# An AdaLN block with routed experts on one core: first batch alone in front, deeper expert pipeline, earlier output sums

### Which function is being tuned?

```python
mod = (silu(c) @ wmod).reshape(8, 6, 1, 256)
sa, ca, ga, sb, cb, gb = (mod[:, j] for j in range(6))
ga, gb = (sign(g) * maximum(abs(g), 0.25) for g in (ga, gb))
h = layernorm(x) * (1 + ca) + sa
K, V = split(h @ W.T)
x = x + ga * (h + softmax(causal(h @ K.T)) @ V)
h = layernorm(x) * (1 + cb) + sb
scores = sigmoid(h @ gate_weight.T)           # 32 experts in 8 groups
chosen = top 6 of (scores + bias) within the 4 best groups
w = 2.5 * scores[chosen] / sum(scores[chosen])
routed = sum over chosen e of w_e * (silu(h @ gu_e[:128].T) * (h @ gu_e[128:].T)) @ dn_e.T
shared = (silu(h @ sg.T) * (h @ su.T)) @ sd.T
out = x + gb * (routed + shared)
```

### What was edited?

The first batch of x is loaded ahead of the modulation weights and gets its statistics alone; the second follows behind. The products for the second layer norm's modulation come after the first keys and values, and the load of the experts' first weights waits for them. On TensorE, turn_hidden runs three blocks behind instead of two and down four instead of three, with turn_hidden ahead of up; the eight expert numbers of a turn come in one register load. Output tiles use four buffers instead of two; both loads of a turn are issued at block 1 instead of at blocks 3 and 6, the sums are spread over six blocks, and the two stores stand in two block slots. A seventh batch (four tiles) is summed that way behind the last block, so four tiles instead of eight are left for the end. For the last batch, the choice of experts comes before the shared expert's gating on VectorE.

```diff
-        rows = [sb(f"rows{p}", [P, NT, ROW]) for p in (0, 1)]
+        late = sb("late", [P, 2 * NT * ROW + KI * S])
+        rows = [late[:, NT * ROW * p:NT * ROW * (p + 1)].rearrange("p (t r) -> p t r", t=NT) for p in (0, 1)]
+        sh = late[:, 2 * NT * ROW:].rearrange("p (k s) -> p k s", k=KI)
...
+        total = [routing[:, D * j:D * (j + 1)] for j in range(NT)]
...
+        YT = NT
...
+        LEFT = NT * (SUMMED + 1)
...
+        ROWS_OF = TOP_K * D
+        yt_early = [shared[:], ga_all[:, 2:8, :].rearrange("p b d -> p (b d)"), late[:, 0:ROWS_OF],
+                    late[:, ROWS_OF:2 * ROWS_OF]]
...
+            load_x = lambda b: sp.dma_start(xs[:, NT * b:NT * (b + 1), :], x[b].rearrange("(t p) d -> p t d", p=P))
+            load_x(0).then_inc(x_loaded[0], 16)
             sp.dma_start(wmod_s[:, :, 0:2 * D], pieces(wmod)[:, :, 0:2 * D]).then_inc(wmod_first, 16)
-            for b in range(2):
-                sp.dma_start(xs[:, NT * b:NT * (b + 1), :],
-                             x[b].rearrange("(t p) d -> p t d", p=P)).then_inc(x_loaded[b], 16)
             sp.dma_start(wT_s, pieces(wT)).then_inc(w_loaded, 16)
             sp.dma_start(wmod_s[:, :, 2 * D:], pieces(wmod)[:, :, 2 * D:]).then_inc(wmod_rest, 16)
+            load_x(1).then_inc(x_loaded[1], 16)
...
+            sp.wait_ge(modT_mm, 2)
...
             def load_tile(b, half, k):
-                if k not in (3, 6):
+                if k != 1:
                     return
-                j = (3, 6).index(k)
-                if j == 0:
-                    for n in range(XG):
-                        sp.wait_ge(y_scattered[n], 16 * (HALF_TURNS * b + half + FIRST_SUM - 2))
-                        apart(sp)
-                sp.wait_ge(tile_free[j], HALF_TURNS * b + half + 1)
-                apart(sp)
-                sp.dma_start(yt_early[j], outputs_of(NT * b + TILES * half + j)).then_inc(tile_loaded[j], 16)
+                for n in range(XG):
+                    sp.wait_ge(y_scattered[n], 16 * (HALF_TURNS * b + half + FIRST_SUM - 2))
+                    apart(sp)
+                for j in range(TILES * half, TILES * (half + 1)):
+                    sp.wait_ge(tile_summed, NT * b + j + 1)
+                    apart(sp)
+                    sp.dma_start(yt_early[j], outputs_of(NT * b + j)).then_inc(tile_loaded[j], 16)
             run_blocks(sp, [load_rows], [0], PAD_TURN, first_rows_of_turn, last_rows_and_table, in_turn=load_tile)
+            for n in range(XG):
+                sp.wait_ge(y_scattered[n], 16 * (done_by(SUMMED) // XG))
+            for j in range(NT):
+                sp.wait_ge(tile_summed, NT * SUMMED + j + 1)
+                sp.dma_start(yt_early[j], outputs_of(NT * SUMMED + j)).then_inc(tile_loaded[j], 16)
...
-            turned_modulation(SB)
-            turned_modulation(CB).then_inc(modT_mm, 1)
-            pe.wait_ge(w_loaded, 16 * 3)
+            pe.wait_ge(w_loaded, 16)
...
             def front(b, m, p):
                 keys(b)
                 values(b)
+                turned_modulation(SB)
+                turned_modulation(CB).then_inc(modT_mm, 1)
+                pe.wait_ge(w_loaded, 16 * 3)
...
+            DEEP = 4
             expert_reg = [pe.alloc_register(f"expert{n}") for n in range(XG)]
-            def load_expert(i, q, n, at):
-                pe.reg_load(expert_reg[n], expert_row[0:1, bass.ds(i, 1)])
+            turn_ago = [pe.alloc_register(f"expert_ago{n}") for n in range(DEEP)]
+            def experts_of_turn(q):
+                if not (isinstance(q, int) and q == 0):
+                    for j in range(DEEP):
+                        pe.reg_mov(turn_ago[j], expert_reg[XG - DEEP + j])
+                if not (isinstance(q, int) and q == BLOCKS // XG):
+                    pe.reg_load(expert_reg, expert_row[0:1, bass.ds(q * XG, XG)])
+            def expert_of(at):
+                reg = expert_reg[at] if at >= 0 else turn_ago[DEEP + at]
+                return pe.snap(reg, min_val=0, max_val=E - 1)
...
-            run_blocks(pe, [turn_rows, up, load_expert, turn_hidden, down], [0, 1, 0, 2, 3], HEAD,
+            run_blocks(pe, [turn_rows, turn_hidden, up, down], [0, 3, 1, 4], HEAD, experts_of_turn,
...
-                if k == XG - 1:
-                    for j in range(TILES):
-                        act.wait_ge(out_ready, NT * b + (TILES * half + j + 1))
-                        apart(act)
-                        store_tile(act, NT * b + (TILES * half + j))
-            run_blocks(act, [copy_rows, silu, copy_hidden, copy_out], [0, 1, 2, 3], 1, in_turn=store_sums)
+                if k >= XG - TILES:
+                    j = k - (XG - TILES)
+                    act.wait_ge(out_ready, NT * b + (TILES * half + j + 1))
+                    apart(act)
+                    store_tile(act, NT * b + (TILES * half + j))
+            run_blocks(act, [copy_out, copy_rows, copy_hidden, silu], [5, 0, 3, 1], 1, in_turn=store_sums)
+            for j in range(NT):
+                act.wait_ge(out_ready, NT * SUMMED + j + 1)
+                store_tile(act, NT * SUMMED + j)
...
+                if at:
+                    dve.wait_ge(sums_ahead, 1)
+                    apart(dve)
+                    link(v.bn_aggr(mv[:, at, :], st[:, at, :]))
...
             def front(b, m, p):
-                turned_modulation(1)
...
+                turned_modulation(1)
...
-            for q in (0, 1):
-                dve.wait_ge(x_loaded[q], 16)
-                apart(dve)
+            dve.wait_ge(x_loaded[0], 16)
+            statistics(0, [0])
+            turned_modulation(0)
+            dve.wait_ge(x_loaded[1], 16)
             sum_ahead(1)
-            statistics(0, [0, 1])
-            turned_modulation(0)
+            statistics(1, [1], at=NT)
             run_batches(dve, front, attention)
...
-            choose_groups(B - 1, lambda: share(B - 1, 0))
+            choose_groups(B - 1)
+            choose_experts(B - 1, (B - 1) % 2)
+            share(B - 1, 0)
             share(B - 1, 1, to=4)
-            choose_experts(B - 1, (B - 1) % 2)
             dve.wait_ge(table_loaded, 1)
-            for j in range(TILES):
-                dve.sem_inc(tile_free[j], 1)
-            expert_reg = [dve.alloc_register(f"dve_expert{n}") for n in range(XG)]
-            def load_expert(i, q, n, at):
-                dve.reg_load(expert_reg[n], expert_row[0:1, bass.ds(i, 1)])
+            dve.sem_inc(tile_summed, NT)
+            expert = {}
+            def experts_of_turn(q):
+                _, regs = nc.values_load_multi_w_load_instructions(
+                    expert_row[0:1, bass.ds(q * XG, XG)], (mybir.EngineType.DVE,), min_val=0, max_val=E - 1,
+                    skip_runtime_bounds_check_because="an entry's number modulo E")
+                expert.update(enumerate(regs))
...
+            def halve(b, j):
+                dve.wait_ge(tile_loaded[j], 16 * (b + 1))
+                apart(dve)
+                some = TOP_K // 2 * D
+                v.tensor_tensor(yt_early[j][:, 0:some], yt_early[j][:, 0:some], yt_early[j][:, some:2 * some], ALU.add
+                                ).then_inc(tile_halved, 1)
+            def pair_up(b, j):
+                dve.wait_ge(tile_halved, NT * b + j + 1)
+                apart(dve)
+                v.tensor_tensor(yt_early[j][:, 0:D], yt_early[j][:, 0:D], yt_early[j][:, D:2 * D], ALU.add
+                                ).then_inc(tile_paired, 1)
+            def finish(b, j):
+                dve.wait_ge(tile_paired, NT * b + j + 1)
+                apart(dve)
+                v.tensor_tensor(total[j], yt_early[j][:, 0:D], yt_early[j][:, 2 * D:3 * D], ALU.add
+                                ).then_inc(tile_summed, 1)
+            def gate_tile(b, j):
+                dve.wait_ge(tile_summed, NT * (b + 1) + j + 1)
+                apart(dve)
+                v.tensor_tensor(total[j], total[j], tile_of(gb_all, 0, b), ALU.mult).then_inc(tile_gated, 1)
+            def add_tile(b, j):
+                dve.wait_ge(tile_gated, NT * b + j + 1)
+                apart(dve)
+                tile = tile_of(xs, 0, NT * b + j)
+                v.tensor_tensor(tile, tile, total[j], ALU.add).then_inc(out_ready, 1)
             def sum_tiles(b, half, k):
...
+                one, two = TILES * half, TILES * half + 1
                 if k == 0:
-                    halve(0)
+                    halve(b, one)
                 elif k == 1:
-                    pair(0)
-                    finish(0)
+                    halve(b, two)
                 elif k == 2:
-                    halve(1)
+                    pair_up(b, one)
+                    pair_up(b, two)
                 elif k == 3:
-                    gate(0)
-                    pair(1)
+                    finish(b, one)
+                    finish(b, two)
                 elif k == 4:
-                    add_x(0)
-                    finish(1)
+                    gate_tile(b, one)
```

(122 more changed lines are left out.)

### What did one profiled run look like?

How to read it: one execution, slowest core, us unless ns; L and a number is a source line. 1 busy time by engine, 2 the same in 40 slices (tenths; PEclk the granted TensorE clock), 3 DMA queues, 4 the chain that set the end, 5 groups by cost and what they waited for, 6 DMA issues and landing times.

```text
span 774.9 us, 19494 instructions
## 1 busy us (share of the span) xinstructions
PE 699.7 (90%) x3422; PEld 520.7 (67%) x3423; DVE 415.1 (54%) x1471; ACT 380.9 (49%) x1179; POOL 415.5 (54%) x437
## 2 busy tenths in 40 slices
PE   2989999999999996899999999999998999898947
PEld 2666766666666654576678878888766666676736
DVE  3257685868586897445433223323455555555525
ACT  2354444343534542245566666666555555555520
POOL 1000757475757575746677776565545454555530
PEclk9999999999999998799999999999999999999989
DMA  5598223232323235746576876565777887777627
GB/s 165 174 361 274 106 90 121 82 121 86 118 85 122 89 121 189 257 129 207 181 257 223 270 235 197 166 182 171 236 240 251 267 270 244 218 249 242 189 107 287
DMA packets 85195, 146.78 MB, mean 189 GB/s; under 512 B 13827, under 2 KB 67485, under 8 KB 84896
## 3 DMA queue, kind: packets, MB, share of 16 engines
q1 hardware_dynamic: 60576, 87.02, 36.0%
q0 software_dynamic: 19968, 55.09, 19.3%
q10 hardware_dynamic: 4608, 4.20, 1.6%
HBM read 81.85 MB, written 68.59 MB: 194 GB/s over the span
## 4 chain that ended last, share of the span: by engine, by line
PE 45%; DVE 20%; DMA 12%; issue 8%; ACT 3%; DVEq 3%; SPq 1%; ACTq 0%; POOL 0%; POOLq 0%
PE bank L841 15%; DMA ga_all<-y_dram 10%; PE bank L874 9%; PE bank L680 4%; PE bank L830 4%; PE bank L647 3%; PE bank L853 2%; PE bank L885 2%; PE bank L804 2%; DVE h2T L1444 2%; DVE dn_s L1347 2%; ACT dn_s L900 1%; DVE dn_s L1350 1%; DMA y_dram<-h,place 1%; DVE th L1221 1%
## 5 line engine op out<-in xcount | busy, mean ns | idle before, releaser
L584 POOL DMA_INDIRECT y_dram<-h,place x224 | 222.6, 994 | 166.5 <-ACT h L1045 60.7
L555 POOL DMA_INDIRECT sorted_dram<-rows,pos x192 | 189.5, 987 | 166.0 <-issue 129.3
L841 PE MATMUL bank<-gu_s,V 128*128 x896 | 231.8, 381 | 6.1 <-ACT V L1025 6.1
L841 PEld LDWEIGHTS bank<-gu_s,V 128*128 128x128 f32 x896 | 152.8, 190 | 20.5 <-issue 8.9
L874 PE MATMUL bank<-dn_s,h2T 128*128 x448 | 141.5, 398 | 0.1
L1045 ACT COPY h<-bank 128x256 f32<-128x256 f32 x224 | 83.7, 374 | 69.0 <-PE bank L874 68.4
L1031 ACT ACTIVATE h2T<-bank 128x128 f32<-128x128 f32 x224 | 62.2, 278 | 69.1 <-PE bank L841 67.8
L1025 ACT COPY V<-bank 128x256 f32<-128x256 f32 x224 | 84.9, 379 | 16.3 <-PE bank L841 10.4
L874 PEld LDWEIGHTS bank<-dn_s,h2T 128*128 128x128 f32 x448 | 67.5, 190 | 24.0 <-issue 5.9
L853 PE MATMUL bank<-ident,h2T 128*128 128x128 f32 x224 | 63.5, 283 | 18.7 <-DVE h2T L1444 18.0
L1037 ACT COPY h2T<-bank 128x128 f32<-128x128 f32 x224 | 58.7, 262 | 19.5 <-PE bank L853 19.2
(11 more groups left out here) (183 smaller groups left out, 982.4 us busy)
## 6 DMA issues: line engine op xcount, KB each, us to landing
hT<-sorted_dram SPq DMA_DIRECT2D x84, 152.0 KB
KT<-sorted_dram SPq DMA_DIRECT2D x84, 152.0 KB
shared<-y_dram SPq DMA_DIRECT2D x12, 768.0 KB
ga_all<-y_dram SPq DMA_DIRECT2D x12, 768.0 KB
gu_s<-guT SPq DMA_DIRECT2D x2, 4096.0 KB, 28.3
gu_s<-y_dram SPq DMA_DIRECT2D x8, 768.0 KB, 9.2
sorted_dram<-pad SPq DMA_DIRECT2D x33, 152.0 KB
V<-sorted_dram SPq DMA_DIRECT2D x28, 152.0 KB
```

Of the source, the lines that this page charges most:

```text
L555: g.indirect_dma_start(out=sorted_dram[:, :], out_offset=bass.IndirectOffsetOnAxis(ap=pos[p][:, t, j:j + 1].bitcast(U32), axis=0), in_=row ...
L584: g.indirect_dma_start(out=y_dram[:, :], out_offset=bass.IndirectOffsetOnAxis(ap=dest[n][:, 0:1].bitcast(U32), axis=0), in_=yb[n], in_offs ...
L841: last = mm(bank[2 + n % 2][:, 0:2 * I], xgT[n % 2][:, P * k:P * (k + 1)], gu_s[:, k, bass.ds(e, 1), :].rearrange("p a n -> p (a n)"), sta ...
```

### What were the times without the change?

| | |
|---|---|
| time, median of 3 runs | 778.59 us (776.38 to 785.39) |
| profiled execution | 776.7 us, span 774.9 us |
| TensorE matmul busy | 699.7 us, 90% of the span |
| TensorE weight load busy | 520.7 us, 67% |
| GpSimd busy | 415.5 us, 54% |
| VectorE busy | 415.1 us, 54% |
| ScalarE busy | 380.9 us, 49% |
| DMA, mean over the span | 189 GB/s |

### Faster or slower?

Faster: a run takes 5.4% less time than it did.

The changed kernel takes 737.32 us (median of 4, 736.13 to 738.4) against 777.62 us (median of 4, 776.38 to 785.39): a ratio of 0.9456, 95% interval 0.943 to 0.9482, about 40 us less. The profiled execution took 737.66 us, its span is 735.9 us.

What follows compares the result with a forecast made beforehand. The prediction took TensorE as running dry once a turn behind VectorE's wait for the second output tile. Its sum was 778.6 - 20 (turns) - 7 (tail) - 5 (front) - 3 (choice of experts) = about 743 us, range 726 to 760.

Steps and rivals of the forecast that it cites:

- The turns with sums: Expert part: early tile loads remove VectorE's wait before the second tile; 15.9 to 14.2 us a turn, minus 20 us.
- What does not come back: Turns with sums: busy DMA and 1.5 MB ahead of row loads keep a turn at 14.2 us, not 13.2.
- The register load: Expert blocks: reading a turn's eight expert numbers in one load is worth nothing, TensorE being already saturated with it.
- The deeper pipeline: Expert part: putting down and turn_hidden one step later adds 1 us at the end.
- Front and choice of experts: Kernel start: one x batch first and turned products moved, minus 5 us; choosing experts before shared gating, minus 3 us.
- Tail: Kernel end: four last loads and 32 matmuls instead of eight and 64, minus 8 us, plus 1 for the pipeline.
- Slower, the other side: Turns with sums: paired tile loads delay row loads, 17.8 us a turn, ending near 787 us; slower given 0.04.

### Why was the prediction right, and where a step of it failed?

The forecast was 743 us (726 to 760), faster; measured were 737.32 us. The main cause of the 40 us is that in the eleven turns with sums TensorE stops at most once a turn instead of twice: 15.90 us a turn became 14.32 us, 17 us of the 39 by which the profiled span fell. Before, it stopped for VectorE behind the second tile and for ScalarE behind its two stores; early tile loads took the first stop away, the deeper pipeline the second, and a wait for row loads is new. The rest of the 39 us is 7 us ahead of the expert part, 8 us in the turns without sums and 6 us at the end. That the total came within 6 us of the forecast is partly luck, since steps of it were wrong in both directions.

- **The turns with sums: nearly right in size, incomplete in mechanism.** The forecast had one loss per turn, VectorE standing about 7 us before the second tile, and took a turn from 15.9 to 14.2 us by issuing the tile loads earlier. The 7 us in the chain of waits are the time that the load took; VectorE stood 13.8 us in ten such waits, 1.4 us each, and TensorE waited 9.4 us for VectorE's products in these turns. With the tile loads issued late again, and the deeper pipeline kept, TensorE waited 10.1 us for VectorE and none for rows; the profiled turn was 14.39 us and the kernel took 743.8 us. So the early loads did remove that wait, but exchanged it for one of about the same length, 9.3 us for row loads. A second loss was not seen: once a turn ScalarE issued both stores back to back, and its next copy came late for TensorE (5.5 us in eleven waits). A block's step there took 2.76 us where 1.63 us is undisturbed, about 1.1 us a turn or 12 us in all. With the shallow pipeline and single register loads put back, the two steps at the stores were 1.0 us too long together; with the deeper pipeline and single register loads, 0.1 us. The new places of the stores alone therefore do not explain it; they were not put back by themselves.
- **What does not come back: right.** The forecast left about 1 us per turn to the row loads that stand behind 1.5 MB of tile loads and to the busy DMA. TensorE's waits for VectorE did turn into waits for row loads, 9.3 us in the eleven turns. With tile loads of a sixth of the bytes (the rest of the outputs left out) a turn took 13.13 us and the kernel 723.73 us, 14 us less. The Trainium skill, page "DMA: Bandwidth & Descriptors", section "Queues, rings and completion order", says that each DMA engine takes the descriptors of a ring in order. The trace agrees so far that a row load issued right behind the two tile loads took 7.4 to 8.5 us to land, but no run here parts that order from shared bandwidth.
- **The register load: wrong.** "Worth nothing, TensorE is already saturated with it" looked at TensorE alone. VectorE reads the same numbers, one per block at 0.31 us, and in the first turns, where it also builds the last batch's table, it is VectorE that sets the pace. With single loads on both engines, and all else as changed, the kernel took 744.6 us, the stretch from the first rows turned to the first sum grew from 224.4 to 229.7 us, and TensorE's waits for VectorE in it from 2.3 to 6.6 us. Apart from some 2 us of the choice of experts, that stretch had no term in the sum; the 8 us by which it shrank are the main reason why the time came out 6 us below the forecast.
- **The deeper pipeline: its use was not seen.** It was priced as a microsecond at the end. In truth it hides ScalarE's stores, as said above, and the load of eight. With the shallow pipeline the kernel took 747.51 us: the same stretch grew by 12 us, and TensorE stood 9.4 us in it behind its own load of eight at the head of its turns, against 1.3 us for VectorE. 7 us of the 12 came back with single loads, and with single loads the depth itself made no difference there (229.8 and 229.7 us). With both the shallow pipeline and late tile loads the kernel took 765.58 us. That is 28 us more than the changed kernel, but not 28 of the 40 us: about 13 of them are lost ahead of the sums to the load of eight, and in the eleven turns TensorE stands 8.3 us behind it, both losses that the kernel before, with its single loads, did not have.
- **Front and choice of experts: right.** Minus 5 and minus 3 us were forecast. The first attention scores start 5.0 us earlier (31.1 to 26.1 us), TensorE turned its first rows 7.2 us earlier, and VectorE's first product of the blocks came 9.3 us earlier (328.3 to 319.0 us). These come from the traces; no run undid them.
- **Tail: forecast too large.** Minus 7 us net was forecast. From the last loads, right behind the last scatter's landing, to the end the time fell from 25.0 to 18.3 us, as 32 matmuls stand for 64. But from the last down product (745.5 and 710.6 us) to those loads (749.87 and 717.57 us) it grew from 4.4 to 7.0 us, where 1 us had been forecast. GpSimd's sequencer stands there for 2.88 us in the chain; why was not tried. So net about 4 us.
- **Slower, the other side:** row loads delayed by both tile loads at once were to make a turn 17.8 us. The delay is real, but on TensorE it is worth 1.2 us per turn, about as much as the wait for VectorE that it replaced.

### What carries over to other kernels?

A saturated engine does not make a cheaper instruction worthless: ask every engine that carries it, and in the stage where that engine has extra work. Before a wait in the chain is taken for the whole loss of a turn, list everything that the bottleneck engine waits for: here a second stop, behind two stores on ScalarE, was worth as much. An unchanged time after undoing one part does not say that the part does nothing, as one wait may have been exchanged for another; compare the waits of the runs, not their times alone. And look for what a deeper pipeline hides, such as a register load at the head of each loop turn. Loads issued early in one large piece can stand ahead of small ones that are due sooner.

### What was not expected of the hardware?

A register load of one number took 0.31 us of an engine's sequencer (median on VectorE and on TensorE) and one of eight 0.62 us on VectorE and 0.68 us on TensorE. With the shallow pipeline TensorE's load of eight, 0.71 us there, left the engine idle at the head of sixteen turns ahead of the sums, 9.4 us in all; with the pipeline one block deeper the same load left no such idle time.
